# A transformer layer on eight cores: attention steps spread over two stages, down weights kept on chip, projection weights streamed

**Profiler page.** How to read it: one execution, slowest core, us unless ns; L and a number is a source line. 1 busy time by engine, 2 the same in 40 slices (tenths; PEclk the granted TensorE clock), 3 DMA queues, 4 the chain that set the end, 5 groups by cost and what they waited for, 6 DMA issues and landing times.

```text
span 1946.3 us, 26945 instructions; the slowest of 8 cores (1941.8 to 1946.3 us)
## 1 busy us (share of the span) xinstructions
PE 1740.8 (89%) x10688; PEld 897.9 (46%) x10688; DVE 890.0 (46%) x1946; ACT 716.1 (37%) x1669; POOL 512.9 (26%) x953
## 2 busy tenths in 40 slices
PE   5988899889998899988998889988899888998889
PEld 2444444444444444444444444444444444444444
DVE  3476323673146721576115761157602676026651
ACT  2344304552145521455124551245512454025540
POOL 5133201441024410234102341034310343103330
PEclk9999999999999999999999999999999999999999
DMA  9955672556626665356753567445582565915555
GB/s 188 166 98 98 118 164 44 109 109 123 137 44 119 109 126 123 61 104 118 133 105 74 101 112 146 89 87 104 103 156 71 91 116 98 162 54 88 95 91 118
DMA packets 67951, 211.90 MB, mean 109 GB/s; under 512 B 7664, under 2 KB 7792, under 8 KB 67312
## 3 DMA queue, kind: packets, MB, share of 16 engines
q0 software_dynamic: 44352, 159.40, 49.4%
q1 hardware_dynamic: 23472, 50.77, 8.7%
HBM read 352.75 MB, written 16.78 MB: 190 GB/s over the span
## 4 chain that ended last, share of the span: by engine, by line
PE 52%; DVE 28%; ACT 16%; issue 2%; DMA 1%; POOL 0%; SPq 0%
PE PG L284 11%; ACT eprobs L447 10%; PE PG L370 9%; PE PG L404 8%; DVE th L582 7%; DVE hT L587 7%; PE PG L288 6%; DVE attnT L528 4%; PE PS L404 4%; ACT th L482 4%; DVE negmax L512 4%; PE PG L424 3%; DVE PS L509 3%; ACT probsT L440 2%; PE PT L404 2%; PE PV L404 2%
## 5 line engine op out<-in xcount | busy, mean ns | idle before, releaser
L370 PE MATMUL PG<-xnT,ring 128*128 128x512 bf16 x3072 | 721.9, 385 | 0.0
L370 PEld LDWEIGHTS PG<-xnT,ring 128*128 128x128 bf16 x3072 | 294.2, 99 | 313.7 <-issue 19.3
L189 POOL DMA_DIRECT2D ring<-ws x288 | 163.1, 566 | 1011.9 <-PE PG L370 681.6
L447 ACT ACTIVATE eprobs<-PS,negmax 128x320 bf16<-128x320 f32 x512 | 265.1, 523 | 299.4 <-DVE negmax L512 299.4
L215 POOL TENSOR_SCALAR mprobs<-eprobs,recip 128x320 bf16<-128x320 bf16 x512 | 264.9, 525 | 362.2 <-DVE recip L520 362.1
L440 ACT ACTIVATE probsT<-PT 128x768 bf16<-128x768 bf16 x256 | 207.7, 811 | 272.2 <-PE PT L329 272.2
L339 PE MATMUL PV<-probsT,vring 128*128 128x128 bf16 x1536 | 129.4, 220 | 165.8 <-DVE attnT L528 165.8
L463 ACT ACTIVATE qz<-PG 64x512 bf16<-64x512 f32 x128 | 75.7, 592 | 464.2 <-PE PG L284 462.7
L512 DVE TENSOR_REDUCE negmax<-PS 128x1 f32<-128x320 f32 x512 | 227.0, 485 | 8.9
L582 DVE SCALAR_TENSOR_TENSOR th<-th,PG 128x512 f32<-128x512 f32 x192 | 130.6, 680 | 213.4 <-ACT th L482 213.4
L284 PE MATMUL PG<-xnT,wqk_sb 128*128 128x512 bf16 x1024 | 224.3, 381 | 1.3 <-ACT xnT L434 1.3
(11 more groups left out here) (59 smaller groups left out, 1208.0 us busy)
## 6 DMA issues: line engine op xcount, KB each, us to landing
ring<-ws POOLq DMA_DIRECT2D x288, 512.0 KB, 6.3
xs<-x SPq DMA_DIRECT2D x64, 256.0 KB, 5.1
y<-xs SPq DMA_DIRECT2D x64, 256.0 KB, 4.7
xs<-x SPq DMA_DIRECT2D x28, 512.0 KB, 4.5
wqk_sb<-wqk POOLq DMA_DIRECT2D x16, 256.0 KB, 12.9
x<-x SPq DMA_DIRECT2D x4, 512.0 KB, 8.4
wv_sb<-wv POOLq DMA_DIRECT2D x2, 1024.0 KB, 26.6
wo_sb<-wo POOLq DMA_DIRECT2D x2, 1024.0 KB, 53.9
```

The costliest lines, as they stand in the source:

```text
L370: m = e.matmul(P[bank], wpiece(n % RING)[:, w, d, :], xnT[:, d, :], start=(d == 0), stop=(d == 7))
L447: e.activation(out=eprobs[:, K % 2, a, :], in_=P[4 + a][:, 0:KW], func=AF.Exp, bias=negmax[:, K % 2, a:a + 1], accum_out=sums[:, K % 2, a: ...
```

**Timings so far.**

| what | value |
|---|---|
| median of 3 runs (lowest to highest) | 1999.37 us (1946.78 to 2172.17) |
| the profiled execution | 1948.21 us, its slowest core's span 1946.3 us |
| TensorE busy | 1740.8 us (89%) |
| VectorE, ScalarE, GpSimd busy | 890.0, 716.1, 512.9 us |
| granted TensorE clock of the cores | 0.991 to 0.993 |
| weight ring, 288 transfers | 512 KB each, median 6.3 us from issue to landing |
| chain that ended last | PE 52%, DVE 28%, ACT 16% |

**Task.**

```python
xn = _layernorm(x, axis=-1)
x = x + _L0_attn_ref(xn, w_qkv, w_out) + _L0_ffn_ref(xn, w_gate, w_up, w_down)

# attention: query i attends keys j with i-255 <= j <= i
q, k, v = jnp.split(xn @ w_qkv, 3, axis=-1)
out = softmax(mask((q / 8) @ k.T)) @ v          # per head
attn = out @ w_out
# feed-forward: integer weights times 1/127
h = jax.nn.silu(xn @ wg.T) * (xn @ wu.T)
ffn = h @ wd.T
```

**Change tried.** An attention step now comes after every 16 products, and goes on through the down stage: 24 steps in gate/up, 8 in down, with their ends. Values are computed two steps at a time, at even steps. VectorE's attention copy stands behind mask and maximum. Down and output weights are kept on chip; the projection weights go through the ring, 12 pieces a block, with gate and up's 24. Down runs one tile of 128 tokens after another in two PSUM banks. The residual's input comes in whole rows through two buffers instead of half rows through four, and the layer norm of the next block moves into the projections.

```diff
-    wqk = A("wqk_sb", [128, 16, 8, 128], BF16)
-    wv = A("wv_sb", [128, 2, 8, 512], BF16)
-    wo = A("wo_sb", [128, 2, 8, 512], BF16)
+    wd = A("wd_sb", [128, NCH, D], BF16)
+    wo = A("wo_sb", [128, NPAIR, D], BF16)
-    xs = A("xs", [128, BT, 512], F32)
+    xs = A("xs", [128, 2, D], F32)
-    probsT = A("probsT", [128, 2, 6, 128], BF16)
+    probsT = A("probsT", [128, 3, 6, 128], BF16)
...
 # GpSimd
+                for j in range(NQKV):
+                    if j < 8:
+                        g.wait_ge(S["pe_qkv"], 24 * b + 2 * j + 2)
+                    elif j % 2 == 0:
+                        g.wait_ge(S["pe_qkv"], 24 * b + 2 * j + 4)
+                    refill(NPC * b + j + RING)
+                    if b == 0 and j % 2 == 1:
+                        keep(3 + j // 2)
+                    if b + 1 < NB and j in (2, 4, 7, 9):
+                        ln_apply(BT * (b + 1) + {2: 0, 4: 1, 7: 2, 9: 3}[j])
+                for gr in range(NG + ND):
+                    k = gr // 4
+                    if gr % 4 == 1 and 1 <= k <= NSTEP:
+                        normalize(b, k - 1)
+                    if gr % 4 == 3 and k < NCH:
+                        n = NPC * b + NQKV + k + RING
+                        if n < NPC * NB:
+                            g.wait_ge(S["pe_gu"], 2 * (NCH * b + k + 1))
+                            refill(n)
+                        if b == 0 and k % 2 == 1:
+                            keep(9 + k // 2)
...
 # TensorE
-                    if gr % 3 == 1:
-                        k = gr // 3
-                        scores(b, k)
-                        if k >= 2:
+                    if gr % 4 == 1 and gr // 4 < NSTEP + 3:
+                        k = gr // 4
+                        if k < NSTEP:
+                            scores(b, k)
+                        else:
+                            e.wait_ge(S["ac_pt"], NSTEP * b + k - 2)
+                        if 2 <= k < NSTEP + 2:
                             transposes(b, k - 2)
-                        if k >= 3:
+                        if k >= 4 and k % 2 == 0:
+                            values(b, k - 4)
                             values(b, k - 3)
...
+                    tl, r = divmod(gr - NG, 16)
...
+                    for s in range(2):
+                        for n2 in range(2):
+                            acc, cols = P[2 * (tl % 2) + n2], slice(n2 * 512, (n2 + 1) * 512)
+                            if r < 12:
+                                c = 2 * r + s
+                                m = e.matmul(acc, hT[:, c, rows], wd[:, c, cols],
+                                             start=(c == 0), stop=False)
...
+                            else:
+                                p = 2 * (r - 12) + s
+                                m = e.matmul(acc, attnT[:, p, rows], wo[:, p, cols],
+                                             start=False, stop=(p == 7))
...
 # VectorE
-                    if gr % 3 == 1:
-                        k = gr // 3
+                for gr in range(NG + ND):
+                    k = gr // 4
+                    if gr % 4 == 1 and k <= NSTEP + 3:
+                        if 1 <= k <= NSTEP:
+                            recips(b, k - 1)
+                        if k < NSTEP:
+                            mask_max(b, k)
                         if k >= 5 and k % 2 == 1:
                             attn_copy(b, k - 5)
-                        if k >= 1:
-                            recips(b, k - 1)
-                        mask_max(b, k)
...
+                    if gr >= NG and (gr - NG) % 16 == 15 and gr < NG + ND - 1:
+                        residual(b, (gr - NG) // 16)
+            residual(NB - 1, 3)
```

More of the change, by code:

```diff
@@ L23 @@
 NCH = HID // TILE
-NWD = 6
-NPC = NCH + 2 * NWD
+NQKV = 12
+NPC = NQKV + NCH
 RING = 6
+NG = 96
+ND = 64
 KW = 320
@@ L41 @@
     "po_zero", "po_var", "po_rs", "po_nb", "po_xn", "po_mp",
-] + [f"dma_qk{u}" for u in range(16)] + ["dma_v0", "dma_v1"]
+] + [f"dma_wd{j}" for j in range(12)] + [f"dma_wo{j}" for j in range(4)]
 def key_segments(t, a):
@@ L120, in wpiece, with vpiece @@
         return ring[:, s, :].rearrange("p (w d f) -> p w d f", w=2, d=8)
-    def dpiece(s):
-        return ring[:, s, :].rearrange("p (c f) -> p c f", c=4)
+    def vpiece(s):
+        return ring[:, s, :].rearrange("p (d f) -> p d f", d=4)
     from contextlib import ExitStack
@@ L151, in _ @@
                         t = BT * (b + 1) + tl
[L152 to L157, removed]
+                        if tl >= 2:
                             q.wait_ge(S["po_xn"], BT * b + tl - 1)
-                        q.dma_start(out=xs[:, 2 * (tl % 2):2 * (tl % 2) + 2, :],
-                                    in_=x_d[t * 128:(t + 1) * 128, :].rearrange(
-                                        "p (c f) -> p c f", c=2)
+                        elif b > 0:
+                            q.wait_ge(S["dma_yb" if tl % 2 else "dma_ya"], 32 * b)
@@ L162, in _ @@
+                        q.dma_start(out=xs[:, tl % 2, :], in_=x_d[t * 128:(t + 1) * 128, :]
                                     ).then_inc(S["dma_xb" if tl % 2 else "dma_xa"], 16)
[L163 to L180, removed]
@@ L181, in _ @@
-            for tl in range(BT):
-                q.wait_ge(S[f"dma_y{tl}"], 32 * NB)
+                for tl in range(BT):
+                    t = BT * b + tl
+                    if tl >= 2:
+                        q.wait_ge(S["dma_yb" if tl % 2 else "dma_ya"], 32 * b + 16)
+                    elif b + 1 < NB:
+                        q.wait_ge(S["po_xn"], BT * b + 3 + tl)
+                    else:
+                        q.wait_ge(S["dma_yb" if tl % 2 else "dma_ya"], 32 * b)
+                    q.dma_start(out=xs[:, tl % 2, :], in_=x_d[t * 128:(t + 1) * 128, :]
+                                ).then_inc(S["dma_xrb" if tl % 2 else "dma_xra"], 16)
+                    if tl >= 1:
+                        q.wait_ge(S["dv_y"], 8 * b + 2 * tl)
+                        q.dma_start(out=y_d[(t - 1) * 128:t * 128, :], in_=xs[:, (tl - 1) % 2, :]
+                                    ).then_inc(S["dma_ya" if tl % 2 else "dma_yb"], 16)
@@ L184, in _ @@
+                q.wait_ge(S["dv_y"], 8 * b + 8)
+                q.dma_start(out=y_d[t * 128:(t + 1) * 128, :], in_=xs[:, 1, :]
+                            ).then_inc(S["dma_yb"], 16)
+            q.wait_ge(S["dma_ya"], 32 * NB)
+            q.wait_ge(S["dma_yb"], 32 * NB)
         @block.gpsimd
@@ L186, in refill, with keep @@
             def refill(n):
-                s = n % RING
-                g.dma_start(out=ring[:, s, :], in_=ws_d[n % NPC]).then_inc(S[f"dma_r{s}"], 16)
+                s, j = n % RING, n % NPC
+                if n < NPC * NB:
+                    g.dma_start(out=ring[:, s, :], in_=wqkv_d[j] if j < NQKV else wgu_d[j - NQKV]
+                                ).then_inc(S[f"dma_r{s}"], 16)
+            def keep(j):
+                if j < 12:
+                    g.dma_start(out=wd[:, 2 * j:2 * j + 2, :], in_=wd_d[j]
+                                ).then_inc(S[f"dma_wd{j}"], 16)
+                elif j < 16:
+                    g.dma_start(out=wo[:, 2 * (j - 12):2 * (j - 12) + 2, :], in_=wo_d[j - 12]
+                                ).then_inc(S[f"dma_wo{j - 12}"], 16)
             def ln_rstd(t):
@@ L221, in normalize @@
                     m.then_inc(S["po_mp"], 1)
-            for u in range(16):
-                g.dma_start(out=wqk[:, u, :, :], in_=wqk_d[u]).then_inc(S[f"dma_qk{u}"], 16)
-                if u == 3:
+            for n in range(RING):
+                refill(n)
+                if n == 2:
                     g.memset(halfc[:], -0.5).then_inc(S["po_zero"], 1)
@@ L231, in _ @@
                         ln_rstd(tl)
[L232 to L237, removed]
+            for j in range(3):
+                keep(j)
             g.memset(qz[0:64, :, :, 64:128], 0.0)._wait_ge(S["po_nb"], 4).then_inc(S["po_zero"], 1)
@@ L277, in projections @@
                 for u in range(24):
[L278 to L281, removed]
+                    n = NPC * b + u // 2
+                    v, tl = divmod(u - 16, 4)
                     for d in range(8):
                         if u < 16:
-                            m = e.matmul(P[u % 4], wqk[:, u, d, :], xnT[:, d, :],
+                            m = e.matmul(P[u % 4], wpiece(n % RING)[:, u % 2, d, :], xnT[:, d, :],
                                          start=(d == 0), stop=(d == 7))
                         else:
-                            tl, n = divmod(u - 16, 2)
+                            n = NPC * b + 8 + 2 * v + d // 4
                             m = e.matmul(P[u % 4], xnT[:, d, tl * 128:(tl + 1) * 128],
-                                         wv[:, n, d, :], start=(d == 0), stop=(d == 7))
+                                         vpiece(n % RING)[:, d % 4, :],
+                                         start=(d == 0), stop=(d == 7))
                         if d == 0:
```

(165 more changed lines are left out.)

90 lines of the change are left out of this document (14 added, 76 removed).

**After the run.** Run time went down by 10.3%.

The changed kernel took 1,747.4 us where the kernel before took 1,946.8 to 1,949.4 us: a ratio of 0.8973, with a 95% interval of 0.8947 to 0.8999.

What follows compares the result with a forecast made beforehand. Gate/up was held to be bound by VectorE's loop with ScalarE, delaying the copy TensorE awaits. With TensorE setting the pace, eight blocks (1,728 us), start (21) and last store (about 10) gave 1,759, predicted as 1,758 us, range 1,730 to 1,830.

Steps and rivals of the forecast that it cites:

- The loop as the bound: Gate/up, VectorE with ScalarE: from one th (tanh multiplication) to the next, with one attention step between, takes 4.1 us.
- TensorE's chunk: Gate/up after the change: 16 products of 0.216 us plus one attention step make 4.5 us, more than the loop's 4.1.
- a step, put at 1.1 us: Gate/up: TensorE's attention products take 34 us of busy time, or about 1.1 us a step.
- Order or spacing: Gate/up: one step per chunk, copy behind the maximum and values a step later; together nearly all of 166 us goes.
- A step that the prediction took for granted: Attention: the copy stands behind the maximum, where VectorE waits for ScalarE, and the value products come one step later.
- The sum: Whole kernel: eight blocks of TensorE work 1,728 us, idle start 21 us, last store about 10 us; about 1,758 us.
- The block: One block at TensorE's pace: projections 41.4, gate/up 117.0 and down 57.6 us make 216 us; eight make 1,728 us.
- The start: First block: its idle start of 21 us stays as before.
- The last store: End of the kernel: the last store adds about 10 us.
- twelve weight pieces inside 41.4 us of projections: Projections: with x and y about 49 us of transfers at 181 GB/s; six waiting pieces cover the 7 us.
- 8.8 MB: Projections: twelve weight pieces with x and y, about 49 us at the 181 GB/s of the start.
- the far end of 2,030 us: Projections: twelve pieces at 6.3 us each take 76 us, eight blocks add 274 us; unlikely, slower by over 2% 0.03.

**Why the prediction was right.**

**The main cause.** TensorE's value products waited for VectorE's copy of the earlier pair out of PSUM, 165.8 us in the kernel before, because that copy stood inside the loop that VectorE and ScalarE run through for every chunk and attention step, and that loop was slower than TensorE: 17.3 us for three chunks with four steps, where TensorE's own work is 14.1 us (48 products of 0.216 us and four steps of 0.94 us, an estimate from starts in stretches without waits). With the copy behind the maximum and the values a step later, and nothing else changed, the kernel took 1,784.0 us instead of about 1,949 us: three chunks with four steps fell from 17.3 to 14.6 us, and the wait vanished. With the rest of the change, one step per chunk, the down stage and the weights, it took 1,747.4 us: TensorE (4.40 us a chunk) is then on average slower than the loop (4.02 us), and after the first block no wait of it is listed. The place of the copy and the values' extra step weren't taken apart at the old spacing. By an estimate the copy is the larger part: where it was put back in the changed kernel it lengthened the loop by 5.06 - 4.02 = 1.04 us, and two copies in three chunks make 2.1 of the 2.7 us.

**The loop as the bound (predicted 4.1 us, right).** The prediction read the loop from one chunk's multiplication by its tanh to the next chunk's in VectorE's timeline, not from VectorE's busy share of 46%, which gives no hint of a bound. It measured 4.02 us without the copy and 5.06 us with the copy put back ahead of the maximum. The average of those, 4.54 us, is above TensorE's 4.40, and that kernel lost 15 us. At all 192 chunks the difference would be 27 us, but TensorE can run ahead of VectorE for a while: in one block VectorE took 9.09 us for two chunks from the first copy on, TensorE 8.80 us for the first half of the stage and 9.08 us only then. TensorE's chunk was predicted at 4.5 us and took 4.40, as a step, put at 1.1 us from busy time, takes 0.94 us from start to start.

**Order or spacing.** The prediction named both and didn't say what each is worth. They overlap: the new order alone gives 165 us, the new spacing, stages and weights with the old order give 168 us (1,780.7 us), and together they give 201 us, since either is enough to bring VectorE close to TensorE. What each leaves can be seen: with the old spacing 26.4 us of waits of the scores for the exponentials, mainly in the chunks that carry two steps, with the old order 24.6 us of waits for the copy. The last 37 us, from the new order alone to the whole change, are 7.0 us less in each block (218.6 to 211.6), some 56 us, less 17 us that the start and the first block take longer (see the sum). How much of them belongs to the spacing and how much to the stages and the weights wasn't separated.

**A step that the prediction took for granted.** It said that the copy goes behind the maximum and the values come a step later as one thing. The first half depends on the second: with the copy behind the maximum and the values not a step later the kernel took 1,982.4 us, and TensorE waited 215.1 us for the copy. The second half without the first, the values a step later and the copy ahead of the maximum, took 1,762.4 us.

**The sum (1,758 us; measured 1,747.4).** Its terms were off by more than its total: 35 and 8 us too much, 7 and 22 us too little. That it came within 11 us is partly luck.

- The block was put at 216 us, from TensorE's busy time in the three stages of before. From projections to projections it measured 896.33 - 684.76 = 211.6 us, so eight blocks were 35 us too long. Busy time in a stage with stalls isn't TensorE's own pace. The end of a run of products is modelled and reaches past the start of the next one: six transposes are listed with 0.50 us, but when nothing waits the next group starts 0.34 us after them. At each of the 154 waits of before, some 0.16 us of the stop is thus counted as busy, about 25 us. Another 16 us are stretches at a lower clock (below). The two make about 41 us, by estimate; the changed kernel has some 6 us of the same kinds in its first block, and TensorE's busy time fell by 38 us with the same products. The Trainium skill says, in "Perfetto Trace Analysis", section "Identifying the Most-Contended Engine", that the busy share of matmuls is no good measure of how near a kernel is to its bound, because they are pipelined. This case agrees that it misleads, but not with the section's reason that such instructions look smaller in the trace: here a run of six is listed with 0.50 us and takes 0.34.
- The start was put at 21 us (TensorE's idle time in the first 70 us of before), and the first block at the length of the others. The first projection began at 28.1 us, and the first block took 261.69 - 28.09 = 233.6 us, 22 us over the later ones: projection weights, gate/up weights and the down weights to be kept all come in at once, at 170 to 193 GB/s, and TensorE waits for them (13 us on the list of waits, with the granted clock at 0.86 from 57 to 82 us and 0.90 from 82 to 99 us). Part of this loss is old: the first block was some 12 us over the later ones in the kernel before, and 8 us over them in the kernel with only the new order (226.7 against 218.6 us). Against that kernel, with the first projection at 28.1 instead of 24.8 us, the changed kernel loses 17 us there; that the weights are the reason is read from the waits, and no run changed them alone.
- The last store was put at 10 us on top of eight blocks, for which the prediction gave no row. On top of the start, the 22 us and eight blocks some 2 us are left; from the end of the last product, listed at 1,740.9 us, to the end of the span it is 4.4 us.

**The transfers.** The prediction held that twelve weight pieces inside 41.4 us of projections would not starve TensorE, since six wait in the ring. It put the bytes that fall there at 8.8 MB, without a row for the sum; at the 188 GB/s that the projections moved, with the DMA engines at 0.96, it is 7.8 MB in 41.4 us. No TensorE wait is listed after 182 us. A piece took 9.1 us from issue to landing in its median, longer than the 6.3 us from which the far end of 2,030 us was worked out; it doesn't matter, as several are on their way at once: one after another, twelve would take 109 us.

**What to carry to other kernels.**

When one engine waits for another that is only half busy, look for the loop: follow the slower engine from one occurrence of an instruction to the next, and see which instructions lie in its chain with a third engine and which could lie in the gap where it waits. An instruction that frees a buffer belongs in that gap, but then its user must come a step later; moving it without the step made the kernel 235 us slower. Before a sum is built on busy time, take the pace of an engine from starts of its instructions in a stretch without waits.

**What the runs showed of the hardware that was not expected.**

A stretch of products after waits can run at the lower of TensorE's two clock levels. The kernel before has in most blocks one group of twelve gate/up products of 4.44 us where the others take 2.75 us; it stands at the start of the row of waits for the copy, and the granted clock, as a share of full speed, was 0.79 over the 8 us around it and 0.60 over the twelve products alone. TensorE's timeline, then the two stretches (start and end, length in us, busy time and number of instructions of TensorE, its weight loads, VectorE, ScalarE and GpSimd, then granted clock, DMA share, GB/s):

```profile
813.34 0.51 PE L339 MATMUL PV<-probsT,vring 128*128 128x128 bf16 x6 [2.08 <-DVE attnT L528]
813.68 4.44 PE L370 MATMUL PG<-xnT,ring 128*128 128x512 bf16 x12
```

```profile
811.00:819.00 8.00, 5.92 (x40) 3.07 (x38) 4.38 (x12) 2.21 (x7) 2.51 (x5) 0.79 0.51 91
813.70:818.00 4.30, 4.30 (x16) 1.63 (x14) 1.29 (x4) 1.13 (x4) 1.96 (x4) 0.60 0.65 117
```

Nine such groups were found, together 16 us over the usual time (three of them in the first block). The Trainium skill, "TensorE: Matmul & The Clock Gate", section "What's actually happening", gives the array's clock two states, 1.2 and 2.4 GHz; a mean of 0.60 over the twelve products agrees with most of them at the lower level and the rest at the higher. The kernel with only the new order has no such group, and its cores' mean granted clock was 1.000 against 0.991 to 0.993 before; so by this count some 16 us of the 165 us that the order gained came back through the clock. Waits alone don't decide it: the kernel with values at each step and the copy behind the maximum waited longer in all, 215.1 us, at a mean clock of 0.994 to 0.996. What sets the lower level off here stays open.
